# Second phase of a fused attention kernel: filters in row and column tiles with the layout turned through DRAM, scores from float32r halves in three passes

### Which function is being tuned?

```python
x = _L0_conv_ref(x, ...)   # 8-head attention over 1024 tokens, 16 channels a head
x = _L1_conv_ref(x, ...)   # whitening within groups of 16 channels
x = _L2_conv_ref(x, ...)   # group norm, then attention with one head of 128 channels
x = _L3_conv_ref(x, ...)   # separable 2x up filter, leaky relu, separable 2x down filter

# inside _L2_conv_ref, for each of 16 batch elements, S = 1024, C = 128
attn = jax.nn.softmax(jnp.einsum('bqc,bkc->bqk', q, k) * C ** (-0.5), axis=-1)
out = jnp.einsum('bqk,bkc->bqc', attn, v)

# inside _L3_conv_ref, images of 32 x 32, 12 taps
out = _sep_upfirdn(out, upf, UP, 1, UP_PAD)          # one axis, then the other: 64 x 64
out = jax.nn.leaky_relu(out, NEG_SLOPE) * FLRELU_SCALE
out = _sep_upfirdn(out, down_filter, 1, DOWN, DOWN_PAD)
```

### Which lines change?

The scores of the second attention take q and k split into a rounded float32r half and a float32r remainder, and add three products (high x high, high x low, low x high) in place of one float32 product. The jobs get fixed banks, 2 to 7. The filters' inputs are no longer transposed by TensorE between the two axes: results go to a DRAM tensor and come back in the other layout. The up filters use 64 rows of the array at a time, the down filter along the width uses tiles of 64 rows and 32 columns.

```diff
 JOBS_B = [
-    (0, "v0", "this"), (1, "turn_x0", "last"), (1, "v1", "this"), (3, "turn_x1", "last"), (4, "up_h0", "last"),
-    (6, "up_h2", "last"), (7, "up_h1", "last"), (7, "up_h3", "last"), (9, "turn_h0", "last"), (10, "turn_h1", "last"),
-    (11, "turn_h2", "last"), (12, "turn_h3", "last"), (13, "up_w0", "last"), (14, "up_w1", "last"), (14, "up_w2", "last"),
-    (15, "up_w3", "last"), (15, "white0", "next"), (16, "up_w4", "last"), (16, "down_w0", "last"), (17, "up_w5", "last"),
-    (17, "white1", "next"), (19, "up_w6", "last"), (19, "mean0", "next"), (20, "up_w7", "last"), (20, "down_w1", "last"),
-    (22, "var0", "next"), (22, "down_w2", "last"), (23, "down_w3", "last"), (25, "turn_w0", "last"), (25, "turn_w1", "last"),
-    (26, "turn_w2", "last"), (26, "qk0", "next"), (27, "turn_w3", "last"), (27, "qk1", "next"), (28, "qk2", "next"),
-    (28, "down_h0", "last"), (31, "qk3", "next"), (32, "down_h1", "last")]
+    (1, "turn_x0", "last", 6), (1, "turn_x1", "last", 7), (2, "up_h0", "last", 6), (2, "up_h1", "last", 7), (3, "up_h2", "last", 6),
+    (3, "up_h3", "last", 7), (4, "v0", "this", 6), (5, "v1", "this", 7), (7, "white0", "next", 6), (9, "white1", "next", 7),
+    (12, "mean0", "next", 6), (13, "up_w0", "last", 6), (13, "up_w1", "last", 7), (15, "var0", "next", 6), (16, "up_w2", "last", 6),
+    (16, "up_w3", "last", 7), (17, "up_w4", "last", 2), (17, "up_w5", "last", 3), (19, "up_w6", "last", 6), (19, "up_w7", "last", 7),
+    (20, "down_w0", "last", 2), (20, "down_w1", "last", 3), (22, "down_w2", "last", 2), (22, "down_w3", "last", 3),
+    (23, "qk0", "next", 4), (24, "qk1", "next", 5), (25, "qk2", "next", 4), (26, "qk3", "next", 5),
+    (30, "down_h0", "last", 6), (32, "down_h1", "last", 7)]
...
+        up_dram = nc.dram_tensor("up_dram", (UP * HS, WS, P), F32, kind="Internal").ap()
+        down_dram = nc.dram_tensor("down_dram", (WS, UP * HS, P), F32, kind="Internal").ap()
...
                 if last:
+                    for k in range(2):
+                        for j in range(2):
+                            moved_b(sp, i, f"up_h{2 * k + j}")
+                            sp.sem_inc(s_passed, 1)
+                        for b in range(2):
+                            sp.dma_start(up_dram.rearrange("h (j b) c -> b h j c", b=2)[b, :, 8 * k:8 * k + 8],
+                                         u_h[64 * b:64 * b + 64, 4 * k:4 * k + 4, :, :].rearrange("p m r c -> p (m r) c")).then_inc(s_upst, 16)
+                    wait_alone(sp, s_upst, 4 * 16 * i)
+                    for a in range(4):
+                        sp.dma_start(z_h[WS * a:WS * (a + 1), :, :], up_dram[16 * a:16 * (a + 1)].rearrange("k w c -> w k c"))\
+                            .then_inc(s_upin, 16)
+                    for e in range(2):
+                        for j in range(2):
+                            moved_b(sp, i, f"down_w{2 * e + j}")
+                            sp.sem_inc(s_passed, 1)
+                        for q in range(4):
+                            sp.dma_start(down_dram.rearrange("w (r b e d k) c -> r d e w b (k c)", r=2, b=2, e=2, d=2)[q // 2, q % 2, e],
+                                         d_w[WS * q:WS * (q + 1), :, :].rearrange("p (b e k) c -> p e b (k c)", b=2, e=2)[:, e])\
+                                .then_inc(s_downst, 16)
+                    wait_alone(sp, s_downst, 8 * 16 * i)
+                    for k in range(2):
+                        sp.dma_start(z_w[:, 8 * k:8 * k + 8, :], down_dram.rearrange("(j w) h c -> (w h) j c", w=2)[:, 8 * k:8 * k + 8])\
+                            .then_inc(s_downin[k], 16)
...
                 elif kind == "up_h":
-                    for c in range(2):
-                        ins = nc.tensor.matmul(bank[:, 2 * P * c:2 * P * (c + 1)], z_x[:, 2 * k + c, :],
-                                               up_m[:, :, :].rearrange("p b o -> p (b o)"), start=True, stop=True)
-                elif kind == "turn_h":
...
+                    r = k % 2
+                    ins = nc.tensor.matmul(bank, up_m[64 * r:64 * r + 64, 2 * r:2 * r + 2, :].rearrange("p b o -> p (b o)"),
+                                           z_x[64 * r:64 * r + 64, 4 * (k // 2):4 * (k // 2) + 4, :].rearrange("p k c -> p (k c)"),
+                                           start=True, stop=True)
+                elif kind == "up_w":
                     if k == 0:
+                        pe.wait_ge(s_upin, 4 * 16 * i)
+                    r = k % 2
+                    ins = nc.tensor.matmul(bank, up_m[64 * r:64 * r + 64, 2 * r:2 * r + 2, :].rearrange("p b o -> p (b o)"),
+                                           z_h[64 * r:64 * r + 64, 4 * (k // 2):4 * (k // 2) + 4, :].rearrange("p k c -> p (k c)"),
+                                           start=True, stop=True)
                 elif kind == "down_w":
-                    pe.wait_ge(s_leaky, 4 * (i - 1) + k + 1)
-                    for c in range(8):
-                        ins = nc.tensor.matmul(bank[:, c * 2 * WS:(c + 1) * 2 * WS], a_w[:, c % 2, 4 * k + c // 2, :],
-                                               down_m[:, :, :].rearrange("p b o -> p (b o)"), start=True, stop=True)
-                elif kind == "turn_w":
...
+                    b = k % 2
+                    pe.wait_ge(s_leaky, 4 * (i - 1) + 2 * (k // 2) + 2)
+                    pe.sem_inc(s_passed, 1)
+                    for q in range(4):
+                        first = 8 * (k // 2) + 4 * (q % 2)
+                        ins = nc.tensor.matmul(bank[TILE * q:TILE * (q + 1), :], down_m[64 * b:64 * b + 64, b, :],
+                                               a_w[64 * b:64 * b + 64, q // 2, first:first + 4, :].rearrange("p k c -> p (k c)"),
+                                               start=True, stop=True)
                 elif kind == "down_h":
-                    moved_b(pe, i, f"turn_w{2 * k}", f"turn_w{2 * k + 1}", but=at % 2)
+                    pe.wait_ge(s_downin[k], 16 * i)
...
-                        ins = nc.tensor.matmul(banks[:, 2 * (s % 2) + k, :], chunk(qk[:, 0, :], s), half(qk[:, 1, :], k), start=True, stop=True)
+                        for j, (of_q, of_k) in enumerate(((0, 0), (0, 1), (1, 0))):
+                            ins = nc.tensor.matmul(banks[:, 2 * (s % 2) + k, :], chunk(q2[:, of_q, :], s), half(k2[:, of_k, :], k),
+                                                   start=(j == 0), stop=(j == 2))
```

More of the change, by code:

```diff
@@ L94, with step_b @@
 JOBS_B = [
[8 rows of a table removed]
[7 rows of a table added]
+BANK_B = {name: bank for _, name, _, bank in JOBS_B}
+def step_b(name):
+    return next(u for u, n, _, _ in JOBS_B if n == name)
 def jobs_b(this, nxt, last):
     on = {"this": this, "next": nxt, "last": last}
-    return [(u, name) for u, name, when in JOBS_B if on[when]]
+    return [(u, name) for u, name, when, _ in JOBS_B if on[when]]
 def roles(i):
@@ L114, in roles, with jobs_before @@
     return 0 <= i < B, 0 <= i + 1 < B, 0 <= i - 1 < B
-def jobs_before(i, jobs, n_banks=1):
+def jobs_before(i, jobs):
     n = [len(jobs(*roles(k))) for k in (-1, 0, 1, B - 1)]
-    assert all(k % n_banks == 0 for k in n)
-    n = [k // n_banks for k in n]
     if isinstance(i, int) and i < 1:
@@ L350, in build @@
         s_leaky = sem("leaky_ready")
+        s_upst = sem("up_h_stored")
+        s_upin = sem("up_h_loaded")
+        s_downst = sem("down_w_stored")
+        s_downin = [sem(f"down_w_loaded{k}") for k in range(2)]
         s_mixbd = sem("mix_ready")
@@ L356, in build @@
         s_bjob = sem("job2_ready")
-        s_bmoved = [sem(f"job2_moved{k}") for k in range(2)]
+        s_hi2 = sem("high_half2_ready")
+        s_bmoved = {bank: sem(f"job2_moved{bank}") for bank in range(2, 8)}
         WLOADS = 16 * (4 + 2)
@@ L374, in jobs_at, with in_bank, before_in @@
             return [n for at, n in jobs_a(*roles(i)) if at == u]
-        def pos_b(i, name):
-            return [n for _, n in jobs_b(*roles(i))].index(name)
         def jobs_b_at(i, u):
             return [n for at, n in jobs_b(*roles(i)) if at == u]
+        def in_bank(i, name):
+            return [n for _, n in jobs_b(*roles(i)) if BANK_B[n] == BANK_B[name]].index(name)
+        def before_in(i, bank):
+            return 1 + jobs_before(i, lambda *on: [job for job in jobs_b(*on) if BANK_B[job[1]] == bank])
         def computed_b(eng, i, name):
-            eng.wait_ge(s_bjob, jobs_before(i, jobs_b) + pos_b(i, name) + 1)
+            eng.wait_ge(s_bjob, jobs_before(i, jobs_b) + [n for _, n in jobs_b(*roles(i))].index(name) + 1)
         def wait_alone(eng, sem, value):
@@ L391, in moved_b, with moved_last_b @@
         def moved_b(eng, i, *names, but=None):
[L393 to L398, removed]
+            for bank in sorted({BANK_B[name] for name in names}):
+                if bank != but:
+                    eng.wait_ge(s_bmoved[bank], before_in(i, bank) + max(in_bank(i, name) for name in names if BANK_B[name] == bank) + 1)
+        def moved_last_b(eng, i, *names):
```

(65 more changed lines are left out.)

47 lines of the change are left out of this document (23 added, 24 removed).

### What does the profiler show before the change?

How to read it: one execution, slowest core, us unless ns; L and a number is a source line. 1 busy time by engine, 2 the same in 40 slices (tenths; PEclk the granted TensorE clock), 3 DMA queues, 4 the chain that set the end, 5 groups by cost and what they waited for, 6 DMA issues and landing times.

```text
span 2916.7 us, 49454 instructions
## 1 busy us (share of the span) xinstructions
PE 2759.0 (95%) x14986; PEld 1372.1 (47%) x14986; DVE 1883.4 (65%) x2161; ACT 1716.6 (59%) x3200; POOL 527.5 (18%) x629
## 2 busy tenths in 40 slices
PE   5999999999999999999999958999999999999998
PEld 2333333333333333333333334666666666666666
DVE  6788778878877887787788803444444444444444
ACT  1777777777777777776777734444444444444442
POOL 3220221122122112112202001111111111111110
PEclk6899999999999999999999978999999999999998
DMA  3123223222322232332232200000000000000000
GB/s 58 31 60 67 52 50 68 60 44 62 69 49 53 61 60 46 64 68 53 48 66 53 47 20 15 8 15 14 14 14 29 14 14 14 14 14 14 14 8 15
DMA packets 63793, 112.50 MB, mean 39 GB/s; under 512 B 32008, under 2 KB 35080, under 8 KB 63752
## 3 DMA queue, kind: packets, MB, share of 16 engines
q1 hardware_dynamic: 63752, 111.97, 17.7%
HBM read 34.25 MB, written 17.33 MB: 18 GB/s over the span
## 4 chain that ended last, share of the span: by engine, by line
PE 89%; ACT 5%; DVE 2%; issue 1%; DMA 1%; POOL 0%; SPq 0%; ACTq 0%; POOLq 0%; DVEq 0%
PE banks L1121 21%; PE banks L1133 18%; PE banks L1260 8%; PE banks L1272 8%; ACT probs L745 5%; PE banks L1283 4%; PE banks L1219 4%; PE banks L1214 4%; PE banks L1048 2%; PE banks L1230 2%; PE banks L1246 2%; PE banks L1204 2%; PE banks L1045 1%; PE banks L1037 1%; PE banks L1058 1%
## 5 line engine op out<-in xcount | busy, mean ns | idle before, releaser
L901 DVE TENSOR_REDUCE neg_max<-banks 128x1 f32<-128x1024 f32 x1024 | 1236.4, 1222 | 298.0 <-PE banks L1110 293.8
L745 ACT ACTIVATE probs<-banks 128x512 f32<-128x512 f32 x2048 | 1092.8, 599 | 404.4 <-PE banks L1121 401.3
L1121 PE MATMUL banks<-qs,ks 50*128 50x512 f32 x2048 | 790.4, 458 | 61.0 <-ACT probs L745 59.5
L1110 PE MATMUL banks<-ks,qs 48*128 48x512 f32 x2048 | 797.0, 466 | 14.1 <-DMA ks<-parts 10.6
L1121 PEld LDWEIGHTS banks<-qs,ks 50*128 50x128 f32 x2048 | 330.4, 188 | 743.7 <-ACT probs L745 427.4
L1133 PE MATMUL banks<-probs,v_ones 128*32 128x512 f32 x4096 | 562.1, 622 | 0.0
L1110 PEld LDWEIGHTS banks<-ks,qs 48*128 48x128 f32 x2048 | 334.2, 191 | 31.6 <-DVE neg_max L901 17.1
L1260 PE MATMUL banks<-qk 128*128 128x512 f32 x512 | 263.6, 607 | 19.3 <-DVE parts L975 16.8
L991 DVE TENSOR_REDUCE neg_max<-banks 128x1 f32<-128x1024 f32 x128 | 156.7, 1225 | 167.7 <-PE banks L1260 167.7
L1272 PE MATMUL banks<-probs,v_new 128*128 128x512 f32 x512 | 258.9, 603 | 0.0
L790 ACT ACTIVATE qk<-banks,qkv_b 128x512 f32<-128x512 f32 x64 | 44.0, 688 | 251.5 <-PE banks L1246 251.5
(11 more groups left out here) (177 smaller groups left out, 2953.2 us busy)
## 6 DMA issues: line engine op xcount, KB each, us to landing
qs<-parts SPq DMA_DIRECT2D x384, 64.0 KB, 2.3
ks<-parts SPq DMA_DIRECT2D x384, 64.0 KB, 2.3
x_in<-in_x SPq DMA_DIRECT2D x16, 512.0 KB, 3.3
heads_out<-pv SPq DMA_DIRECT2D x256, 32.0 KB
x_res<-in_x SPq DMA_DIRECT2D x16, 512.0 KB, 4.1
inv<-inv_dram SPq DMA_DIRECT2D x16, 512.0 KB
xc_dram<-centered SPq DMA_DIRECT2D x16, 512.0 KB, 4.8
x_in<-xc_dram SPq DMA_DIRECT2D x16, 512.0 KB, 3.5
```

The costliest lines, as they stand in the source:

```text
L745: nc.scalar.activation(probs[:, g % RING, q, :], banks[:, ring_bank(i, j), :], ACT.Exp, scale=SCALE0).then_inc(s_exp, 1)
L901: nc.vector.tensor_reduce(neg_max[:, p % 2, j, c:c + 1], banks[:, 2 * j:2 * j + 2, :].rearrange("n a m -> n (a m)"), AX_X, ALU.max, negate ...
L1110: ins = nc.tensor.matmul(banks[:, 2 * (t % 2) + k, :], qs[r:r + KROWS, p, c * P:(c + 1) * P], ks[r:r + KROWS, p, k * HALF:(k + 1) * HALF], ...
L1121: nc.tensor.matmul(bank, ks[r:r + KROWS + 2, p, c * P:(c + 1) * P], qs[r:r + KROWS + 2, p, k * HALF:(k + 1) * HALF], start=True, stop=True ...
```

### How fast was the old version?

| what | value |
|---|---|
| time, median of 3 (lowest, highest) | 2917.59 us (2914.7, 2921.71) |
| the profiled execution: time, span | 2918.53 us, 2916.7 us |
| 2200 to 2900 us: TensorE, VectorE, ScalarE, GpSimd busy | 686.43, 335.09, 308.88, 118.71 us |
| the same stretch: granted clock, DMA | 0.99, 14 GB/s |
| load of xc, 512 KB, second phase: issue to landing | 3.5 us |
| store of xc, 512 KB, first phase: issue to landing | 4.8 us |

### What did the forecast say?

TensorE was taken to bound the second phase (busy 686 of 700 us). Per element, about 14 us of matmul time saved less 3 us of stalls gave 11 us, times 16 = 180 us: 2735 us, range 2680 to 2820.

### Faster or slower?

Faster: a run takes 5.0% less time than it did.

| | before | after |
|---|---|---|
| time, median (lowest, highest) | 2918.64 us (2914.7, 2921.71) | 2771.21 us (2763.14, 2784.35) |
| span of the profiled execution | 2916.7 us | 2764.9 us |

The ratio is 0.950, with a 95% interval of 0.9458 to 0.9542: the kernel is 5% faster, by 147 us between the medians and 151.8 us between the two traces.

The account below looks back on a forecast made before the run.

Parts of the forecast that it names:

- The removed matmul time: Second phase, TensorE: matmul time saved by transposes, up filters, down filter along the width and scores, together about 14 us per element.
- The transposes: Between the filters: two sets of sixteen TensorE transposes removed per element, 2 x 1.75 = 3.5 us saved.
- The row pairs of the up filters: Up filters: matmuls on row halves run side by side at 0.86 us a pair, saving 3.4 (width) and 1.7 us (height).
- float32r pairs of the first phase: Price source for row pairs: two float32r matmuls on the two 64-row halves together take 0.33 us.
- The down filter: Down filter along the width: 7.0 us becomes 3.4 in column tiles, saving 3.5 us, or 5.2 if row halves overlap too.
- A float32r pass at 128 rows: Score products: one of the 48 passes per element costs an estimated 0.25 us, at most 0.33.
- the scores' saving: Second attention's scores: 13.8 us per element becomes 12.0, saving 1.8 us, with a loss of 2.0 as bound.
- The stalls: TensorE, taking its work in order, waits some 3 us per element, mostly at the last filter.
- The trips: DRAM store and load replacing transposes: 11 to 17 us, against about 14 us of TensorE work before width filter, 10 before last.
- have room: Second phase: VectorE and ScalarE, at 48% and 44%, were said to have room.
- The time per element before: Second phase of the kernel before: an element takes (2793.0 - 1782.8) / 15 = 67.3 us.
- The way to end slower: Float32r passes cost 0.33 us and DRAM trips come over 7 us late: about 2980 us; chance of slower 0.07.

### Why was the prediction right in its time, and where its steps missed?

**The main cause.** TensorE's matmul time sets the pace of the second phase before and after, and the change takes 13.4 us of it from each element (67.8 us busy before, 54.4 after). The time per element, from the start of one element's filters to the next, fell from 68.93 to 58.37 us; the other 2.8 us went to new waits. Three parts were shown on the chip, each by undoing it alone: with 32 transposes per element put in again an element took 3.76 us more (61 us of the whole kernel), with the filters over 128 rows instead of two row halves side by side 3.93 us more (65 us), with the scores back in one float32 product 2.53 us more (35 us). Together that is 10.2 us of time, and 11.0 us of TensorE's busy time (3.7, 4.7 and 2.6). The fourth part is the down filter along the width in four column tiles: four jobs of 1.74 us, 7.0 in all, against 2 x 1.85 = 3.7 us when its tiles have all 128 rows, so 3.3 us. It is read from two timelines and was not tried alone. 11.0 + 3.3 = 14.3 is 0.9 us more than the 13.4 measured, so the account of the parts is good to about 1 us and no better.

**The time.** Forecast were 2735 us and a range of 2680 to 2820; it was 2771.21, inside. The saving was forecast as 180 us and was 147. (2917.6 - 180 is 2738; the forecast's 2735 is 3 us off its own sum.)

**The removed matmul time, forecast as 14 us per element, was 13.4.** The terms were less good than their sum: their errors went both ways, and that they cancelled is luck. The transposes were forecast at 3.5 us and cost 3.76 when put back. The row pairs of the up filters were taken at 0.86 us, as if two halves ran side by side for nothing. They take 1.06, and beside a value product the work around each loses another 0.20. Net a pair is worth 0.46 us ahead of a value product and 0.64 ahead of a float32r score, so six of them are worth 3.3 us where 5.1 were forecast. This term was mis-sized most. The forecast had taken the price from float32r pairs of the first phase, with 50 and 48 rows, at 0.33 us; one full float32r pass takes 0.26, so a pair costs more than a full pass there too. The down filter gained more: its row halves do overlap as well, and two of its jobs take 1.02 to 1.14 us, so 4 x 1.74 - 2 x 1.08 = 4.8 us where the sum had 3.5 (5.2 if they overlapped). A float32r pass at 128 rows, estimated at 0.25 us, takes 0.26; the scores' saving, forecast as 1.8 us, was 2.5, since the transposes next to a float32r score got cheaper too (0.35 for 0.44 us).

**The stalls, forecast as 3 us per element at the last filter, were of that size but at other places.** The step that failed is the forecast that the trips through DRAM come late in every element, mostly at the last filter; that the size came out near is luck. The trips were estimated at 11 to 17 us, with 14 us of TensorE work to cover the one before the width filter and 10 us for the one before the last filter. In the last iteration, where TensorE waits for them, they take 13.8 and 10.3 us; in a middle iteration the work and waits over them take 17.8 and 11.6 us. So neither shows, the second by a margin of about 1 us, and the waits for them are zero in 14 of 15 iterations. What opened were waits for copies: the height filter for VectorE's copies of the turned input, the `v` projection for ScalarE's copies of the height filter, the width filter for the banks that the mean and the variance of the next element's group norm had used one slot before. TensorE's idle time went from 1.1 to 3.95 us per element. The sentence that VectorE and ScalarE "have room" was true of their busy time and said nothing of the time between a copy and the job that needs it. With the height filter, `v`, the mean, the first width filter and VectorE's first leaky-relu operation in other slots, and nothing else changed, the element took 55.49 us and TensorE was idle for 1.44 us of it; its waits for the mean, for the variance and for the copies ahead of `v` were gone, and the kernel took 2727.27 us.

**The end was missed altogether.** The same trips that are free in the middle have no cover in the last iteration, where only the filters of element 15 are left. TensorE waits 11.86 us for the first and 9.10 us for the second. With both left out in that iteration (which then filters old data) the kernel took 2751.49 us, and the stretch from the start of the last element's filters to the end 32.5 us instead of 52.6. Before, with the transposes, that stretch took 41.8, so the end gives back 10.8 us of the gain. This and the count of elements explain most of the distance to the forecast: 11 us were multiplied by 16 (180 us, rounded up from 176), but only 15 iterations run at the full saving, 10.56 x 15 = 158.4 us.

**The time per element before was misread.** The forecast had 67.3 us from the distance of the first and last matmul of the variance, one pair per element, divided by 15. The first of these distances is that of the opening iteration, which has no filters and is shorter (1782.83 to 1825.68 us, 43 us). Between the starts of the filters of consecutive elements it is 68.93 us. The error did not enter the sum.

**The way to end slower** needed a float32r pass of 0.33 us and trips over 7 us late. Neither came: a pass takes 0.26 us, and TensorE does not wait for a trip in the middle iterations.

The Trainium skill, "TensorEngine Tiling (Array Packing)", Key Properties, says that tiles take loads and matmuls in parallel, and that a change of the tiling mode, as against a change of tile, drains TensorE. The traces agree with the first: a row pair takes 1.06 us where its two matmuls over all rows take 1.72. They fit the second: behind a row pair a value product takes 0.96 us and 0.09 us appear ahead of it. With the up filters over all 128 rows both are gone (0.86 us, and no gap), while behind the down filter's jobs, then still in column tiles of 128 rows and 32 columns, the value product keeps its 0.96 us. That the extra time is the drain was not tried by itself.

### What carries over to other kernels?

When one engine sets the pace, take matmul time by its distance from start to start and count on it fully; but when work goes to tiles of the array, add what each change of tiling costs the instructions around it. That tiled jobs next to one another would save some of it was not tried. A slow detour through DRAM is free while other work covers it, so look for the iteration where nothing does: the last one pays for it in full. And after jobs have become shorter, space them again: a copy needs the same time as before, while the slot between it and the job that waits for it has shrunk. Count this distance in microseconds of work, with what stands ahead of the copy on its own engine, and not in slots.

### What did the runs show of the hardware?

- Three float32r passes over 128 rows with 512 columns take 0.78 us, 0.26 each, where one float32 product takes 0.86. Four float32 transposes of 128x128 take 0.44 us ahead of float32 work and 0.35 ahead of a float32r score.
- In the changed kernel sixteen matmul instructions of 512 columns on tiles of 64 rows and 32 columns (eight float32 matmuls, two instructions each) take 1.02 us together. With tiles of 128 rows and 32 columns they take 1.85 us. One full-size float32 matmul, two instructions, takes 0.86.
- In the last iteration of the changed kernel the granted clock was at its lower level (0.50, 1.2 GHz) from 2718 us on, behind waits of 0.67, 0.87 and 1.19 us, then through the idle 11.86 us of the first trip and the work from 2731.2 to 2737 us. It was 0.99 from 2739.4 to 2745 us, and 0.50 again in the idle time of the second trip and through the last filter. The 32 matmul instructions of that filter took 7.06 us, against 1.73 for sixteen in the middle at 1.00. The kernel before has no idle time over 1.21 us there, yet its last filter took 7.09 us at 0.50 as well: there the clock was 1.00 until 2900 us and 0.50 from 2901.7 us on, behind waits of 0.49 and 1.20 us.
